# Two recurrent mixing layers with a mixture of experts: a third shared chunk of the fourth batch ahead of the experts, the last two batches reworked, and a new order on all engines

### What is the reference?

```python
def bi_wkv(r, k, v, w, u, cond):      # per batch and channel, over 256 tokens
    ek = exp(min(k, 30)); ekv = ek * v
    # nf, df: a_t = a_(t-1) * decay + ekv_t, and the same with ek_t; nb, db: backwards
    num = nf + nb - ekv + euk * v;  den = df + db - ek + euk
    return sigmoid(r) * num / max(den, 1e-8) * scale
h = bi_wkv(x, f, f, w0, u0, cond)
# 8 experts, the best 2 of each token, at most 320 tokens an expert
routed = sum_j cw_j * ((silu(buf @ w_gate_e) * (buf @ w_up_e)) @ w_down_e)
shared = (silu(h @ Ws_gate) * (h @ Ws_up)) @ Ws_down        # inner width 704
x1 = x + routed + shared
h1 = bi_wkv(x1, f, f, w1, u1, cond)
out = x1 + relu(h1 @ W_up.T) @ W_down.T + sum(rw) * (h1 @ W_expert)   # rw: softmax of the top 2 logits
```

### Which lines change?

It does five things. `SPLIT` goes from 2 to 3, so chunk 2 of batch 3 stands ahead of the experts and not behind them. The idle products are counted anew (`EARLY` 7 to 8, `FILL` 17 to 15 in all, `WARM` 4, 2, 3 to 1, 2, 3). `AHEAD` goes from 5 to 4. The tables that place recurrence steps, routing, scatters and the splitting of expert weights get other numbers. In the last layer batch 2 joins `DIRECT` and its `finish` moves behind the top-two search of batch 3; batch 3 makes its expert products first (into `tp`), takes relu in two halves and makes its down products half by half (into `hb`).

```diff
-SPLIT = 2
+SPLIT = 3
...
-EARLY = 7
-FILL = {3: 15, 9: 2}
-AHEAD = 5
...
+EARLY = 8
+FILL = {2: 4, 3: 6, 6: 3, 11: 2}
+AHEAD = 4
...
-WARM = (4, 2, 3)
...
+WARM = (1, 2, 3)
...
-SPREAD = {6: 0, 8: 1, 9: 1, 10: 1, 13: 8, 15: 8}
...
+SPREAD = {7: 0, 10: 2, 15: 8}
...
+        def y_bank(b, i):
+            return dn[i] if b + 1 < B else hb[2 + i]
+
+        def ex_bank(b, i):
+            return hb[2 + i] if b + 1 < B else tp[i]
...
             for b in range(B):
                 scales(nchunks + b)
-                act.wait_ge(up1_ready, b + 1)
+                if b == B - 1:
+                    dth_1(b)
...
+                else:
+                    for o in range(CH):
+                        act.wait_ge(up1_ready, b + 1 + o)
+                        nc.scalar.activation(hid1[:, b % 2, o], hb[1 - o][:, 0:T], ACT.Relu,
+                                             scale=oscale[:, b:b + 1]).then_inc(hid1_ready, 1)
...
+            def finish(b):
+                for i in range(TB):
+                    n_ = b * TB + i
+                    if b in DIRECT:
+                        v.wait_ge(ex_taken, n_ + 1)
+                    else:
+                        v.wait_ge(ex_added, n_ - TB + 1)
+                    v.wait_ge(y_ready, n_ + 1)
+                    nc.vector.tensor_tensor(xt[:, n_], y_bank(b, i)[:, 0:C], xt[:, n_], ALU.add).then_inc(y_done, 1)
...
+                if b == B - 1:
+                    finish(b - 1)
+                direct = b in DIRECT
...
+                if b != B - 2:
+                    finish(b)
...
+                else:
+                    expert1(b)
+                    up1(b)
...
+                else:
                     for c in range(CH):
...
+                        pe.wait_ge(hid1_ready, b + 1 + c)
+                        for i in range(TB):
+                            down1(i, c)
```

More of the change, by code:

```diff
@@ L719, in _ @@
                     high_h1(b + 1)
-                act.wait_ge(dtop1_ready, b + 1)
-                nc.scalar.activation(dth1[:, b], dtop1[:, b], ACT.Tanh, scale=halfo[:, b:b + 1]).then_inc(dth1_ready, 1)
-                if 1 <= b < B - 1:
+                if b + 1 < B:
+                    dth_1(b)
+                if b not in DIRECT:
                     act.wait_ge(dth1_ready, b + 1)
@@ L1020, in _ @@
                 for i in range(TB):
[L1021 removed]
+                    n = tick(nc.vector.max(top1[:, b, i], ex_bank(b, i)[:, C:C + E]))
                 after(n)
@@ L1035, in _ @@
                 if direct:
-                    v.wait_ge(rw_ready, 1 if b == 0 else 4 * (B - 2) + 2)
+                    v.wait_ge(rw_ready, sum(1 if d in DIRECT else 4 for d in range(b + 1)))
                     for i in range(TB):
@@ L1043, in _ @@
                     combine(b + 2)
-                for i in range(TB):
-                    n_ = b * TB + i
-                    if direct:
-                        v.wait_ge(ex_taken, n_ + 1)
-                    else:
-                        v.wait_ge(ex_added, n_ - TB + 1)
-                    v.wait_ge(y_ready, n_ + 1)
-                    nc.vector.tensor_tensor(xt[:, n_], dn[i][:, 0:C], xt[:, n_], ALU.add).then_inc(y_done, 1)
+                if b != B - 2:
+                    finish(b)
         @block.tensor
@@ L1246, in _, with up1, expert1 @@
             idle_products(WARM[2], hb[1])
+            def up1(b):
+                for o in range(CH):
+                    for c in range(CH):
+                        at = c * C + o * P
+                        dst = hb[b % 2][:, o * T:(o + 1) * T] if b + 1 < B else hb[1 - o][:, 0:T]
+                        if b == 0:
+                            last = mm(dst, l1_s[:, at:at + P], h1[:, b % 2, c], c == 0, c == CH - 1)
+                        else:
+                            mm(dst, l1_r[:, 0, at:at + P], h1_r[:, b % 2, 0, c], c == 0, False)
+                            mm(dst, l1_r[:, 0, at:at + P], h1_r[:, b % 2, 1, c], False, False)
+                            last = mm(dst, l1_r[:, 1, at:at + P], h1_r[:, b % 2, 0, c], False, c == CH - 1)
+                    if b + 1 == B and o + 1 < CH:
+                        last.then_inc(up1_ready, 1)
+                last.then_inc(up1_ready, 1)
+            def expert1(b):
+                for i in range(TB):
+                    for c in range(CH):
+                        at = CH * C + c * (C + E)
+                        dst, rows = ex_bank(b, i)[:, 0:C + E], slice(i * P, (i + 1) * P)
+                        if b == 0:
+                            last = mm(dst, h1[:, b % 2, c, rows], l1_s[:, at:at + C + E], c == 0, c == CH - 1)
+                        else:
+                            mm(dst, h1_r[:, b % 2, 0, c, rows], l1_r[:, 0, at:at + C + E], c == 0, False)
+                            mm(dst, h1_r[:, b % 2, 0, c, rows], l1_r[:, 1, at:at + C + E], False, False)
+                            last = mm(dst, h1_r[:, b % 2, 1, c, rows], l1_r[:, 0, at:at + C + E], False, c == CH - 1)
+                last.then_inc(ex_ready, 1)
             for b in range(B):
@@ L1281, in _ @@
-                last.then_inc(ex_ready, 1)
-                if b >= 1:
+                    if b >= 1:
+                        pe.wait_ge(ex_taken, b * TB)
+                    expert1(b)
+                else:
+                    expert1(b)
+                    up1(b)
+                if b == 0:
+                    pe.wait_ge(sh_taken, B)
+                elif b + 1 < B:
                     pe.wait_ge(y_done, b * TB)
                 else:
-                    pe.wait_ge(sh_taken, B)
-                pe.wait_ge(hid1_ready, b + 1)
@@ L1287, in _, with down1 @@
-                for i in range(TB):
+                    pe.wait_ge(ex_taken, b * TB)
+                def down1(i, c):
+                    at = L1X + c * C
+                    last = mm(y_bank(b, i)[:, 0:C], hid1[:, b % 2, c, i * P:(i + 1) * P], l1_s[:, at:at + C], c == 0, c == CH - 1)
+                    if c == CH - 1:
+                        last.then_inc(y_ready, 1)
+                pe.wait_ge(hid1_ready, b + 1)
+                if b + 1 < B:
+                    for i in range(TB):
+                        for c in range(CH):
+                            down1(i, c)
+                else:
@@ L1288, in _ @@
                     for c in range(CH):
-                        at = L1X + c * C
-                        last = mm(dn[i][:, 0:C], hid1[:, b % 2, c, i * P:(i + 1) * P], l1_s[:, at:at + C], c == 0, c == CH - 1)
-                    last.then_inc(y_ready, 1)
+                        pe.wait_ge(hid1_ready, b + 1 + c)
+                        for i in range(TB):
+                            down1(i, c)
 def rev(a):
```

72 lines of the change are left out of this document (25 added, 47 removed).

### Where does the old version spend its time?

The page is one execution under the profiler, slowest core; times in us unless marked ns, Lnnn a source line. Parts: engine busy times, 40 slices in busy tenths (PEclk is TensorE's granted clock), DMA queues, the critical chain, the costliest instruction groups (busy, mean ns, idle before and its releaser), DMA issues.

```text
span 164.0 us, 2547 instructions
## 1 busy us (share of the span) xinstructions
PE 149.4 (91%) x804; PEld 131.5 (80%) x804; DVE 129.2 (79%) x287; ACT 82.9 (51%) x189; POOL 103.9 (63%) x109
## 2 busy tenths in 40 slices
PE   0296999999999999998999999999999999889991
PEld 0276888888898888886999999999988787778890
DVE  0899999979999987804979949899799564797644
ACT  3799973766071253004377743883843201537740
POOL 5384666896899777793347743665845777774230
PEclk9999999999999999999999999999999999999999
DMA  3999999998200133219902072022222233334111
GB/s 113 263 336 367 415 396 365 215 228 327 74 0 4 64 111 111 72 44 322 349 2 82 0 244 80 2 80 80 80 83 80 64 96 104 92 98 128 64 64 64
DMA packets 14844, 23.63 MB, mean 144 GB/s; under 512 B 1974, under 2 KB 10375, under 8 KB 14704
## 3 DMA queue, kind: packets, MB, share of 16 engines
q1 hardware_dynamic: 13152, 19.48, 36.9%
q0 software_dynamic: 1536, 3.99, 7.8%
q10 hardware_dynamic: 144, 0.00, 0.0%
HBM read 15.29 MB, written 8.39 MB: 144 GB/s over the span
## 4 chain that ended last, share of the span: by engine, by line
PE 60%; DVE 15%; POOL 11%; issue 6%; DMA 5%; ACT 1%; DVEq 0%; POOLq 0%
PE hb L1056 29%; PE dn L1056 25%; POOL buf L514 5%; POOL mup_s L514 5%; PE tp L1177 3%; DMA wu_s<-wu 2%; DMA mup_s<-slots_out,get_at 2%; PE tp L1095 2%; DVE rden L861 2%; DVE nf L772 1%; DVE df L772 1%; DMA slots_out<-outb 1%; DVE dk L823 1%; DVE ek L790 1%; PE dk L1056 1%
## 5 line engine op out<-in xcount | busy, mean ns | idle before, releaser
L1056 PE MATMUL hb<-xc,sup_s 128*128 128x256 f32 x136 | 31.3, 381 | 0.0
L621 ACT ACTIVATE gate_a<-hb 128x256 f32<-128x256 f32 (+3 forms) x38 | 15.3, 404 | 30.9 <-PE hb L1056 27.4
L1056 PEld LDWEIGHTS hb<-xc,sup_s 128*128 128x128 f32 x136 | 25.4, 190 | 3.2
L1056 PE MATMUL hb<-bufT,mup_w 128*112 128x320 f32 (+1 forms) x144 | 23.6, 317 | 0.0
L1056 PE MATMUL dn<-mdn_s,hidm 112*128 112x256 f32 x96 | 22.1, 380 | 0.0
L1056 PEld LDWEIGHTS hb<-bufT,mup_w 128*112 128x112 f32 (+1 forms) x144 | 21.4, 179 | 0.7 <-issue 0.3
L1056 PE MATMUL dn<-sdn_s,hid 128*128 128x256 f32 x96 | 21.5, 380 | 0.1
L1056 PEld LDWEIGHTS dn<-sdn_s,hid 128*128 128x128 f32 x96 | 18.2, 190 | 2.9 <-DVE hid L889 0.5
L1056 PEld LDWEIGHTS dn<-mdn_s,hidm 112*128 112x128 f32 x96 | 17.7, 190 | 2.4 <-issue 0.3
L424 POOL DMA_INDIRECT slots_in<-htok,put_at x16 | 15.9, 991 | 4.6 <-issue 4.6
L451 POOL TENSOR_TENSOR mup_w<-mup_s,mup_w 128x704 fp32r<-128x704 f32 x8 | 13.7, 1708 | 5.5 <-ACT mup_w L636 5.5
(11 more groups left out here) (148 smaller groups left out, 306.0 us busy)
## 6 DMA issues: line engine op xcount, KB each, us to landing
mup_s<-mup SPq DMA_DIRECT2D x4, 704.0 KB, 13.4
slots_in<-outb SPq DMA_DIRECT2D x10, 256.0 KB, 11.1
slots_out<-outb SPq DMA_DIRECT2D x8, 256.0 KB, 2.1
buf<-slots_in SPq DMA_DIRECT2D x4, 384.0 KB, 4.4
k<-k_cm SPq DMA_DIRECT2D x4, 256.0 KB, 4.0
xc<-x_cm SPq DMA_DIRECT2D x4, 256.0 KB, 7.0
sup_s<-sup SPq DMA_DIRECT2D x2, 512.0 KB, 7.3
xt<-x_tm SPq DMA_DIRECT2D x1, 1024.0 KB, 11.3
```

The source lines that it names most:

```text
L621: nc.scalar.activation(dst, src, ACT.Silu).then_inc(silu_ready, 1)
L1056: return nc.tensor.matmul(dst, w, m, start=first, stop=last)
```

### How long did it take before?

| | us |
|---|---|
| median of 3 runs (165.51 to 165.52) | 165.51 |
| the profiled execution | 165.76 |
| its span, first to last instruction | 164.0 |
| PE busy in the span | 149.4 |
| DVE busy | 129.2 |
| POOL busy | 103.9 |
| ACT busy | 82.9 |

### Faster or slower?

Run time went down by 0.66%.

The changed kernel takes 164.48 us (median of 6 runs, 164.32 to 164.90). The kernel before takes 165.51 (165.42 to 165.56) beside it. The ratio is 0.9934, with a 95% interval from 0.9911 to 0.9958: faster by 1.03 us. On another chip the same pair stood at 164.59 and 165.52, ratio 0.9935 [0.992, 0.995].

A forecast was written before the change was run, and what follows sets the result against it. PE's list was taken to bound the kernel from 30.12 to the last expert product, then POOL's gathers and batch 3's chain; +0.64 - 0.43 + 0 + 0 - 0.92 = -0.71, so 165.51 becomes 164.8 us, range 164.1 to 165.6.

The forecast's parts named there:

- the likeliest case: The forecast of 164.8 us itself, with its own range from 164.4 to 165.17; chance 0.62.
- The start, +0.64: Start up to batch 1's turning on PE: 19 products behind 22.54, so the turning starts at 30.76, not 30.12.
- From there to the slots, -0.43: Batch 1's turning to the slots' turning: 95 products on PE instead of 96; the slots' turning starts at 75.46.
- The load of `buf`: Load that held PE 0.50 us at 76.35: ends 1.2 us earlier, gives nothing because DVE's first split holds PE.
- move with that turning, by +0.21: Start of the experts: follows the slots' turning on PE, 0.21 us later than before.
- Experts, 0: Expert stage: PE's list unchanged, recurrence steps fit beside it, tightest margin 0.5 us in expert 3; no change.
- Rival 4: Slower: the expert stage stalls, DVE's `hidden` of expert 3 late for PE's bank at 98.80; 166.4 us, chance 0.12.
- Behind the experts, 0: Stage behind the experts: PE has 4 products fewer, 1.73 us, but POOL's gathers set the stage; no change.
- rival 2: POOL's gathers shrink or stretch; if half of the 1.1 us goes, 164.25 us; chance 0.12.
- The last two batches, -0.92: Batches 2 and 3 of the last layer: the new end brings the last add to 160.84 us instead of 161.76.

The follow-up runs named there:

- the order-alone run: The kernel before with the changed kernel's tables, SPLIT 3 and idle counts, but the old end of the last layer: 165.41 us, ratio 0.9981.
- the first run with two chunks: The changed kernel with two chunks of the fourth batch's shared MLP ahead of the experts instead of three, weights' load in its old place: 165.12 us.

### Why was the prediction right, and where its terms were off?

The forecast was 164.8 and -0.71; measured 164.48 and -1.03, inside the range and inside the likeliest case's own range. The parts were off, in opposite directions, so some of this closeness is luck.

**The start, +0.64: right.** 30.78 was measured for 30.76, behind idle products and without a wait.

**From there to the slots, -0.43: -0.63 measured.** The count is right: the trace has 190 records of this size between the two turnings, 95 products, and 192 before. 0.10 of the other 0.20 fell between the turnings of batches 1 and 2, 0.08 behind that of batch 3. What made it I can't say. So the slots' turning came at 75.28, not 75.46.

**The load of `buf`: mis-sized, and wrongly priced at nothing.** The last scatter came 0.43 earlier and not 1.2: POOL stood 1.24 ahead of the scatter at 46.48, a wait that the walk of its list had missed. And the step "it gives nothing: the third piece waited for DVE's split of the first" took one wait for the only one. The split that sets the experts is the third, which comes behind that of the second piece, and that one behind the load. It ended at 78.68 in before (77.66 + 1.02) and at 78.58 in after, although the turning started 0.03 later: 0.13 came through. So the experts did not "move with that turning, by +0.21"; they moved with the third split. The run with one splitting ahead shows what the order that I had called safe was worth: 1.89 us of lateness cost 1.41 at the first gather, with 0.5 of margin in all.

**Experts, 0: right,** with no stall; the stage ended 0.07 early (123.84 against 123.91) and not 0.21 late, as it began early. Rival 4 is out.

**Behind the experts, 0: about right in size, wrong in the reason.** I had POOL's 16 gathers set this stage. The last one came 1.04 earlier and batch 3 started 0.14 earlier relative to the first gather. Leaving four gathers out moved the median by nothing that can be told. Two chains of about equal length lead to the last layer's batch 3: the gathers, and DVE's, ACT's and PE's work on batches 1 and 2. The second is in none of my rows, as in the trace of before DVE waited for the last gather (0.22) and its own list stood right behind. Without any gather to wait for DVE reaches that tile 22.83 behind the first gather, in the four profiles with an early landing at 23.06 to 23.12, in after at 23.27. Of rival 2 the first half happened (the gathers into `mup_s` shrank by 0.168 each, more than the half of 0.139 that I had named) and its price did not.

**The last two batches, -0.92: -0.57 in the trace.** From batch 3's first product to the last add it took 5.63; I had 5.28, before had 6.20. The 24 products took 3.14 (155.36 to 158.50) and not 2.97, which is 0.17. From the first down product to the first add it took 1.64 (158.50 to 160.14) and not 1.47: 0.07 of that is the gap between the first two records of these products, the rest the way from PE's last product to DVE. The two adds took what I had given them, 0.85. The mechanism was right: PE releases the first of the two last adds, DVE's scaled products end at 159.72 and nothing waits for them. The two relu halves take 0.47 each; I had 0.4 in the sum and 0.69 as the case that would still be in time.

**The parts by themselves.** My terms gave the order +0.21 and the end -0.92. The runs give the order about -0.2 alone (interval from -0.75 to +0.12) and, on top of the new end, 164.5 against 165.02, so -0.4 to -0.5; the end about -0.6 alone. The sum came out near the forecast partly because these errors cancel: the new order did not cost 0.21, and the new end gave 0.3 less than I had. Which piece of the new order gives its share is not shown. In the traces the first gather is 0.06 earlier and batch 3 another 0.14; as to the third chunk ahead of the experts, the median without it is 0.5 to 0.6 higher in one pair of kernels and 0.6 lower in another.

### What carries over to other kernels?

Where one engine shows no gap for 45 us, adding work to it costs its whole length, but taking work away may give a part or nothing (0.34 of 0.43 in one run, nothing of 1.73 in the median of another): follow back what the next stage needs (here scatters, load, three splits) and compare its arrival with the engine's. A wait that the trace names hides the ones right behind it; price a release by every step up to the consumer, not by the wait shown. With several variants profiled, look for the event from which a later one keeps a constant distance: here 48.44 to 48.48 us in 14 profiles, which names the event that sets the stage. And if a long chain of transfers ends at the same time as the compute beside it, shortening one alone may give nothing, as leaving out four gathers did.

### What did the hardware show that I had not expected?

**The same load lands at two distances from its issue.** The second piece of the slots (384 KB) landed 3.36 to 3.59 us behind its issue in 12 of the 14 profiles and 4.59 and 4.57 behind it in two, the order-alone run and the first run with two chunks, where it let PE go at 76.97 and 76.96. I took the 776 KB load issued right behind the slots' four for the cause. That is not shown. Nine profiles with that load in its old place have the short distance too, and that none of the three profiles with it moved is late (3.40 to 3.46) proves little. In the kernel after itself the median did not change. The pair of medians that speaks for it, 165.12 and 164.01, was taken on two chips. What makes the piece late stays open.

**POOL's and DVE's additions: who starts first counts.** DVE's add into `xt` takes 0.96 when POOL's two (1.60) start 0.05 ahead of it (150.80 and 150.85 in after). In the run without the second idle products DVE's started first, at 150.65 and POOL's at 150.83, and took 0.48:

```profile
150.65 0.48 DVE L1014 SCALAR_TENSOR_TENSOR xt<-mup_s,cw,xt 128x256 f32<-128x256 f32 x1
```

POOL's two took 1.59 together in that case as well, but not in the same parts: the first of them, which started second, took 0.89 and the other 0.74, where in after the first, started before DVE's, took 0.73 and the other, begun while DVE's add still ran, 0.91. The Trainium skill (SBUF — State Buffer, SBUF: two separate sides) says that the one that starts first holds the shared port pair for the whole instruction and the other blocks. DVE's side agrees: 0.48 when first, 0.96 when second. POOL's side agrees in kind: each of its adds that started while DVE's ran took 0.15 to 0.18 longer than the other of its pair. That is less than the 0.30 that DVE's add still had to go in the run without the second idle products, so the rows do not show a full block. From the first gather to batch 3's first product four profiles of the new order with three chunks and all gathers, with the short add, took 28.03 to 28.10, the seven with the long one 28.28 to 28.44 (the kernel before among them): some 0.3 us goes with this race and with the landing of the last gather that decides it. In those seven DVE's first add of that tile began 0.02 or 0.03 behind that landing; in the four the gather had landed at least 0.09 before.
